# Final adds by ScalarE and accumulating DMA, a softmax chain on undivided exponentials, and last scans in quarters

### What is the reference?

```python
def _gn(v, G=32, eps=1e-5): ...   # group norm over groups of 4 channels

def conv(x, Wa, ba, Wp, bp, temp, denom_bias):      # x: (64, 128, 64, 25)
    w = einsum('nctv,oc->notv', x, Wa) + ba          # to (N, 8 heads, 1600, 16)
    w_sq = w * w
    denom = maximum(cumsum(w_sq, axis=2), 1e-12)
    tmp = sum(w_sq / denom + denom_bias, axis=-1) * temp
    Pi = softmax(tmp, axis=2)                        # over the 1600 positions
    dots = cumsum(w_sq * Pi[..., None], axis=2) / (cumsum(Pi, axis=2) + 1e-8)[..., None]
    y = -(w * Pi[..., None]) / (1.0 + dots)
    y = einsum('nctv,oc->notv', y, Wp) + bp + res    # res is the normed x
    return relu(y)

x = x + conv(_gn(x), ...)
```

### What was edited?

Three things change. First, the final step of images 0 to 6 is relu(projection + bias + rstd x) on ACT into w; x itself is stored to the output by plain DMAs early on, and a DMA issued by POOL adds each half of w onto it. Image 7 keeps the step on DVE. Second, the softmax chain no longer divides the exponentials by their sum: PE copies them with a shifted column and a start column into one row in PSUM, one DVE scan sums them, one operation each makes U and the inverse row, and the sum comes in as the scale of ACT's Ln (through a new small copy, "sigma"). Third, the addend and scan of images 5 to 7 go in quarters of 400 positions, with inverse in columns from 0 and rho in columns from 512 of the PSUM unit, so that one can be written while the other is read. The order lists are new.

```diff
-FINAL_ON_ACT = []
+FINAL_ON_ACT = [0, 1, 2, 3, 4, 5, 6]
 
 LEFT_UNIT_FROM = 4
+FINE = [5, 6, 7]
...
+        inv.4.1 rmax.7 proj.3.1 rho.4.1 sums.7 res.4.0 rho.5.0 inv.5.0 res.4.1 inv.5.1 zero.4.1.1 rho.5.1
+        inv.5.2 zero.4.1.1 rho.5.2 inv.5.3 proj.4.0 rho.5.3 inv.6.0 proj.4.1 rho.6.0 inv.6.1 res.5.0 rho.6.1
+        inv.6.2 res.5.1 rho.6.2 inv.6.3 zero.5.1.2 rho.6.3 proj.5.0 inv.7.0 rho.7.0 proj.5.1 inv.7.1 rho.7.1
+        res.6.0 inv.7.2 rho.7.2 res.6.1 proj.6.0 inv.7.3 proj.6.1 rho.7.3 res.7.0 res.7.1 proj.7.0 proj.7.1
...
+        lng.3 lnc.7.0 exph.5 expg.3 relu.2.1 expc.7.0 exph.6 lnc.7.1 sigma.5 expc.7.1 relu.3.0 sigma.6 exph.7
+        relu.3.1 lng.4 expg.4 sigma.7 relu.4.0 lng.5 relu.4.1 expg.5 lng.6 relu.5.0 expg.6 relu.5.1 lng.7.0
+        expg.7.0 relu.6.0 relu.6.1 lng.7.1 expg.7.1
...
+        b.4.1 maxh.7 ebias.7 scan.4.1 d.7 u.7 ru.7 b.5.0 invrow.7 scan.5.0 b.5.1 scan.5.1 b.5.2 scan.5.2 b.5.3
+        scan.5.3 b.6.0 scan.6.0 b.6.1 scan.6.1 b.6.2 scan.6.2 b.6.3 scan.6.3 b.7.0 scan.7.0 b.7.1 scan.7.1 b.7.2
+        scan.7.2 b.7.3 scan.7.3 y.7.1 final.7.0 final.7.1
...
+        addo.1.1 lo.4 addo.2.0 y.3.0 rhorow.5 addo.2.1 rest.5 y.3.1 lo.5 addo.3.0 rhorow.6 rest.6 lo.6 addo.3.1
+        rhorow.7 rest.7 lo.7 y.4.0 y.4.1 addo.4.0 addo.4.1 y.5.0 y.5.1 addo.5.0 y.6.0 y.6.1 y.7.0 addo.5.1
+        addo.6.0 addo.6.1
...
+        storex.0 storex.1 out.0.0 out.0.1 out.0.2 stack.0 storex.2 out.1.0 out.1.1 out.1.2 storex.3 stack.1
...
+        row = [t[:, ROW_AT:ROW_AT + SIX + 2] for t in head_ps]
...
+            def store_x(n):
+
+                sp.wait_ge(x_loaded[n], 16)
+                sp.dma_start(out_v[n, :, :], xt[n][:, :]).then_inc(x_stored[n], 16)
...
-                one(soft_at(n, SIXTEENTHS, SIXTEENTHS + 1), mat["same"], esum[:, n:n + 1])
-                one(soft_at(n, SIXTEENTHS + 1, SIXTEENTHS + 2), mat["before"], esum[:, n:n + 1])
-                one(soft_at(n, SIXTEENTHS + 2, SIXTEENTHS + 3), mat["shift"], E[:, n % 2, SIX - 1:SIX]).then_inc(sums_ps, 1)
-
-            def spread(n, which, h, done):
-
-                for j in (2 * h, 2 * h + 1):
-                    for q in range(PER_QUARTER):
-                        start = j % 2 * QUARTER + q * SIX
+                i, ends = n % 2, E[:, n % 2, SIX - 1:SIX]
+                nc.tensor.matmul(row[i][:, 0:1], mat["before"], esum[:, n:n + 1], start=True, stop=False,
+                                 skip_group_check=True)
+                nc.tensor.matmul(row[i][:, 0:1], mat["unshift"], ends, start=False, stop=True, skip_group_check=True)
+                one(row[i][:, 1:2], mat["shift"], ends)
+                one(soft_at(n, SIXTEENTHS, SIXTEENTHS + 1), mat["share"], esum[:, n:n + 1])
+                one(row[i][:, 2:SIX + 2], mat["ident"], E[:, i, :]).then_inc(sums_ps, 1)
+
+            def spread(n, which, q, done):
+
+                quarters = [q] if n in FINE else [2 * q, 2 * q + 1]
+                for j in quarters:
+                    for p in range(PER_QUARTER):
+                        if n in FINE:
+                            start = (0 if which else BANK) + p * SIX
+                        else:
+                            start = j % 2 * QUARTER + p * SIX
                         for lo, hi in pieces(start, start + SIX):
                             at = which * SIX + lo - start
                             row = upper(stack[n % 2][:, j, at:at + hi - lo])
-                            last = nc.tensor.matmul(scan_unit[:, lo:hi], sel_sb[:, q, :], row, start=True, stop=True,
+                            last = nc.tensor.matmul(scan_unit[:, lo:hi], sel_sb[:, p, :], row, start=True, stop=True,
                                                     skip_group_check=True)
                 last.then_inc(done, 1)
 
-            def inverse(n, h):
-                if h == 0:
+            def inverse(n, q):
+                if q == 0:
                     pe.wait_ge(stacked[n], 16)
-
-                if n or h:
-                    pe.wait_ge(g_done, 2 * n + h)
-                spread(n, 1, h, inv_ps)
-
-            def rho(n, h):
-                pe.wait_ge(b_done, 2 * n + h + 1)
-                spread(n, 0, h, rho_ps)
+                if n in FINE and (q or n - 1 in FINE):
+                    pe.wait_ge(b_done, before_step(n, q))
+                elif n or q:
+                    pe.wait_ge(g_done, before_step(n, q))
+                spread(n, 1, q, inv_ps)
+
+            def rho(n, q):
+                if n in FINE:
+                    pe.wait_ge(stacked[n], 16)
+                    pe.wait_ge(g_done, before_step(n, q))
+                else:
+                    pe.wait_ge(b_done, before_step(n, q) + 1)
+                spread(n, 0, q, rho_ps)
...
+            def sum_of_channel(n):
+
+                act.wait_ge(inv_done, n + 1)
+                act.activation(sigma[:, n:n + 1], soft_at(n, SIXTEENTHS, SIXTEENTHS + 1), ACT.Copy).then_inc(sigma_done, 1)
+
             def ln_g(n, h=None):
-                act.wait_ge(g_done, upto(n, h))
-                act.activation(cut(gt[n], h), cut(gt[n], h), ACT.Ln, scale=LN_SCALE).then_inc(lng_done, halves(h))
...
-            def add_x(n, h):
-
+            def add_out(n, h):
                 pool.wait_ge(relu_done, finals(n, h, True))
-                pool.tensor_tensor(cut(wt[n], h), cut(wt[n], h), cut(xt[n], h), ALU.add).then_inc(x_added, 1)
-
-            steps = {"addx": add_x, "rstd1": one_plus_rstd, "biaso": bias_of_out, "resid": residual_matrix, "y": y, "rhorow": rho_row,
+                if h == 0:
+                    pool.wait_ge(x_stored[n], 16)
+                pool.dma_start(cut(out_v[n], h), cut(wt[n], h), accum_op=ALU.add).then_inc(added, 16)
...
-            def sum_reciprocal(n):
+            def sum_of_e(n):
+
                 dve.wait_ge(sums_ps, n + 1)
-                dve.reciprocal(rsum[:, n:n + 1], soft_at(n, SIXTEENTHS, SIXTEENTHS + 1)).then_inc(rsum_done, 1)
-
-            def probabilities(n):
-                i = n % 2
-                dve.wait_ge(rsum_done, n + 1)
-                dve.tensor_scalar(P[i], E[:, i, :], rsum[:, n:n + 1], FLOOR, ALU.mult, ALU.max).then_inc(p_done, 1)
-                dve.tensor_scalar(d_start[:, n:n + 1], soft_at(n, SIXTEENTHS + 1, SIXTEENTHS + 2), rsum[:, n:n + 1],
-                                  CUM_EPS, ALU.mult, ALU.add).then_inc(d_start_done, 1)
-
-                dve.tensor_scalar(p_before[i], soft_at(n, SIXTEENTHS + 2, SIXTEENTHS + 3), rsum[:, n:n + 1],
-                                  rows_sb[:, 2:3], ALU.mult, ALU.max).then_inc(p_before_done, 1)
-
-            def sum_of_p(n):
-
-                i = n % 2
-                dve.wait_ge(p_done, n + 1)
-                dve.wait_ge(d_start_done, n + 1)
-                dve.tensor_tensor_scan(D[:, i, :], P[i], E[:, i, :], d_start[:, n:n + 1], ALU.add,
+                dve.tensor_tensor_scan(D[:, n % 2, :], row[n % 2], idle[:, 0:SIX + 2], 0.0, ALU.add,
                                        ALU.bypass).then_inc(d_done, 1)
 
             def product_u(n):
                 i = n % 2
                 dve.wait_ge(d_done, n + 1)
-
                 if n >= 2:
                     dve.wait_ge(rho_done, n - 1)
-                dve.tensor_tensor(U[:, i, 1:SIX + 1], P[i], D[:, i, :], ALU.mult).then_inc(u_done, 1)
-                dve.wait_ge(p_before_done, n + 1)
-                dve.tensor_scalar(U[:, i, 0:1], p_before[i], d_start[:, n:n + 1], None,
-                                  ALU.mult).then_inc(u_first_done, 1)
+                dve.scalar_tensor_tensor(out=U[:, i, :], in0=row[i][:, 1:SIX + 2], scalar=FLOOR, in1=D[:, i, 1:SIX + 2],
+                                         op0=ALU.max, op1=ALU.mult).then_inc(u_done, 1)
...
-                dve.tensor_tensor(parts[i][:, 0, SIX:2 * SIX], P[i], ru[:, i, :], ALU.mult).then_inc(inv_done, 1)
-
-            def addend(n, h):
-
-                if h == 0:
+                dve.scalar_tensor_tensor(out=parts[i][:, 0, SIX:2 * SIX], in0=row[i][:, 2:SIX + 2], scalar=FLOOR,
+                                         in1=ru[:, i, :], op0=ALU.max, op1=ALU.mult).then_inc(inv_done, 1)
+
+            def scan_cols(n, q):
+                wide = TV // scan_steps(n)
+                return q * wide, (q + 1) * wide
+
+            def addend(n, q):
+                lo, hi = scan_cols(n, q)
+                if q == 0:
                     dve.wait_ge(ratio_done, upto(n, 1))
-                dve.wait_ge(inv_ps, 2 * n + h + 1)
-                dve.scalar_tensor_tensor(out=half(gt[n], h), in0=half(gt[n], h), scalar=1.0, in1=scan_unit[:, 0:HALF],
-                                         op0=ALU.add, op1=ALU.mult).then_inc(b_done, 1)
-
-            def scan(n, h):
-                dve.wait_ge(rho_ps, 2 * n + h + 1)
-                dve.wait_ge(b_done, 2 * n + h + 1)
-                if h:
-                    dve.wait_ge(g_done, 2 * n + 1)
-                dve.tensor_tensor_scan(half(gt[n], h), scan_unit[:, 0:HALF], half(gt[n], h),
```

(114 more changed lines are left out.)

39 lines of the change are left out of this document (12 added, 27 removed).

### Where does the old version spend its time?

The page is one execution under the profiler, slowest core; times in us unless marked ns, Lnnn a source line. Parts: engine busy times, 40 slices in busy tenths (PEclk is TensorE's granted clock), DMA queues, the critical chain, the costliest instruction groups (busy, mean ns, idle before and its releaser), DMA issues.

```text
span 173.4 us, 3283 instructions; the slowest of 8 cores (171.0 to 173.4 us)
## 1 busy us (share of the span) xinstructions
PE 145.6 (84%) x1014; PEld 99.8 (58%) x1014; DVE 143.9 (83%) x231; ACT 87.8 (51%) x117; POOL 50.2 (29%) x61
## 2 busy tenths in 40 slices
PE   6988978888989899989887797977795899898990
PEld 5866756565765677655654464536463466546540
DVE  0547978999999999999997998999996686694952
ACT  2024388599868756354690698657017006035230
POOL 0001020320026063452008076003932630806600
PEclk9995799999999999999999999999997899999999
DMA  4999990000001233221340016222116236204044
GB/s 136 261 306 323 331 330 30 2 0 0 4 0 31 60 100 89 83 75 56 85 191 4 2 33 219 83 86 103 49 41 247 73 95 214 87 10 189 0 189 189
DMA packets 6960, 19.08 MB, mean 110 GB/s; under 512 B 544, under 2 KB 3744, under 8 KB 6944
## 3 DMA queue, kind: packets, MB, share of 16 engines
q1 hardware_dynamic: 6944, 18.89, 33.0%
HBM read 9.87 MB, written 9.01 MB: 109 GB/s over the span
## 4 chain that ended last, share of the span: by engine, by line
PE 27%; ACT 20%; issue 19%; DVE 19%; DMA 7%; POOL 4%; DVEq 1%; SPq 0%; ACTq 0%; POOLq 0%
PE w_unit L390 9%; DVE g L761 7%; PE out_unit L473 4%; ACT g L551 4%; DMA early_sb<-in_first 4%; ACT cum L535 4%; POOL w L615 3%; PE out_unit L464 3%; ACT g L547 3%; PE head_ps L327 3%; ACT w L526 3%; ACT cum L531 3%; DVE cum L679 3%; DVE cum L664 2%; DVE w L769 2%
## 5 line engine op out<-in xcount | busy, mean ns | idle before, releaser
L615 POOL TENSOR_TENSOR w<-w,g 128x799 f32<-128x799 f32 (+1 forms) x15 | 28.0, 1880 | 35.6 <-ACT g L551 35.1
L761 DVE TENSOR_TENSOR_SCAN g<-scan_unit,g 128x800 f32<-128x800 f32 x16 | 29.6, 1847 | 4.0 <-PE scan_unit L430 3.8
L390 PE MATMUL w_unit<-x,wa_scaled 128*128 128x512 f32 (+1 forms) x64 | 26.8, 544 | 6.7 <-ACT w L526 3.1
L547 ACT ACTIVATE g<-g 128x1600 f32<-128x1600 f32 (+2 forms) x10 | 12.7, 1268 | 30.6 <-DVE g L761 30.6
L327 PE MATMUL head_ps<-idle 128*128 128x224 f32 x92 | 23.7, 402 | 1.8 <-DVE idle L630 1.6
L520 ACT ACTIVATE g<-w_unit,bias_w 128x800 f32<-128x800 f32 x16 | 14.8, 924 | 19.6 <-PE w_unit L390 13.3
L430 PE MATMUL scan_unit<-stack,sel 96*128 96x100 bf16 (+2 forms) x288 | 17.8, 204 | 6.8 <-DVE g L761 3.5
L430 PEld LDWEIGHTS scan_unit<-stack,sel 96*128 96x128 bf16 x288 | 14.7, 98 | 14.4 <-issue 12.1
L651 DVE BATCH_NORM_STATS2 bn<-x 128x6 f32<-128x400 f32 x32 | 16.1, 563 | 8.1 <-DMA x<-in_x 8.1
L464 PE MATMUL out_unit<-x,residual 128*128 128x512 f32 (+2 forms) x48 | 20.2, 546 | 2.2 <-DVE w L769 2.0
L390 PEld LDWEIGHTS w_unit<-x,wa_scaled 128*128 128x128 f32 x64 | 11.7, 200 | 17.3 <-issue 17.1
(11 more groups left out here) (74 smaller groups left out, 201.7 us busy)
## 6 DMA issues: line engine op xcount, KB each, us to landing
x<-in_x SPq DMA_DIRECT2D x7, 800.0 KB, 16.0
out<-w SPq DMA_DIRECT2D x7, 800.0 KB, 3.6
bounce<-parts SPq DMA_DIRECT2D x24, 100.0 KB
stack<-bounce SPq DMA_DIRECT2D x8, 300.0 KB, 3.1
...
```

The source lines that it names most:

```text
L390: last = nc.tensor.matmul(w_unit[:, lo:hi], wa_scaled[n][:, :], xt[n][:, h * HALF + lo:h * HALF + hi], start=True, stop=True)
L547: act.activation(cut(gt[n], h), cut(gt[n], h), ACT.Ln, scale=LN_SCALE).then_inc(lng_done, halves(h))
L615: pool.tensor_tensor(cut(wt[n], h), cut(wt[n], h), cut(gt[n], h), ALU.mult).then_inc(y_done, 1)
L761: dve.tensor_tensor_scan(half(gt[n], h), scan_unit[:, 0:HALF], half(gt[n], h), gt[n][:, HALF - 1:HALF] if h else 1.0, ALU.mult, ALU.add).t ...
```

### What were the times without the change?

| | |
|---|---|
| median of 3 runs | 174.67 us |
| profiled execution, its own time | 174.94 us |
| its span on the slowest core (others 171.0 and up) | 173.4 us |
| PE busy | 145.6 us (84%) |
| DVE busy | 143.9 us (83%) |
| ACT busy | 87.8 us (51%) |
| POOL busy | 50.2 us (29%) |
| DMA moved | 19.08 MB, mean 110 GB/s |

### What happened to the run time?

The kernel now needs 2.6% more time.

The changed kernel takes 179.27 us (median of five runs, 178.51 to 182.52) against 174.67 us: 1.0256 times the time before, 95% interval 1.0224 to 1.0288. Forecast were 159.5 us, at most 168.

What follows compares the result with a forecast made beforehand. DVE was taken to bound the kernel first, then a round trip between DVE and PE. The sum was 174.7 - 11 - 7 + 3.5 = 160.2 us, a little less for late finals: 159.5 us, range 151.5 to 168.

Steps and rivals of the forecast that it cites:

- 0.5 us, for landing late at the end: Output of the kernel: adding DMAs may land late, 0.5 us given back.
- The 11 us credited for DVE's lighter load: 40 to 130 us: final adds and five small chain operations, 16.4 us, leave a hardly idle DVE; 11 us credited.
- The 7 us for the quarters: Addends and scans of images 5 to 7: 31.8 us in halves become 24 to 25 in quarters, 7 less.
- the prediction had allowed 0.7 us: Behind 140 us: finals of images 4 to 6 leave DVE's queue, taking the sum from 160.2 to 159.5 us.
- The 3 us to be given back: Kernel's end: relus 6.0 and 6.1 precede the last Ln on ACT, starting it some 3 us after the scan.
- the strongest way to the slower side: Every image: POOL's adding DMAs hold up its y products and parts, x stores small transfers; 176 us, slower 0.05.

### Why was the prediction wrong?

The kernel became 2.6% slower because its output is finished by adding DMAs. With the addition alone taken out, x stores and POOL's halves kept, it took 170.4 us; with it, 179.3. The prediction gave these DMAs 0.5 us, for landing late at the end. That is the step that failed: it priced them by their own late landing alone, and nothing else of the kernel was let feel them. It put the x stores at nothing; they came to 2.9 us by the medians, an amount that the intervals leave open.

**What an add costs.** In the DMA queues, 14 plain halves issued by POOL took 9.1% of the 16 engines' 164.1 us, and 14 adding halves of the same bytes 21.9% of 174.9 us (core 1 each time): 1.1 us against 2.7 us of all 16 engines for each half, with 64 more packets. The Trainium skill, "DMA: Bandwidth & Descriptors", section "Rules for kernel authors", says that an accumulate reads its destination and writes it later; the trace's longer occupancy and its additional packets agree with that, while the HBM read figure of the profile's page stands at 10.00 MB with and without adding and does not show the read.

**Who pays for it.** Two things. First, each image's softmax factors go through memory in small transfers (parts, then a stack of 300 KB), and the scans cannot start before. With adds in flight three stack transfers on core 1's critical chain took 4.35, 4.64 and 5.57 us; in the kernel without adds two stood there, of 3.22 and 2.97 us. PE's waits for the stack grew from 3.0 to 7.7 us there. Adding for images 0 to 3 alone, whose adds fall beside these transfers, put the first quarter addend at 138.0 us instead of 129.3 and the time at 177.0 us. Second, the last stores of 400 KB took 5.1 and 5.6 us beside the late adds instead of 2.4 and 3.0; adding for images 4 to 6 alone left the addend at 129.9 us and put the time at 174.0 us; no adds at all gave 170.4 us. The same page of the Trainium skill, section "Issuing engines are not separate DMA queues", says that DMAs started by different engines run on the same 16 DMA engines and interleave; that is what these transfers, issued by SP, show beside POOL's adds. Whether the small transfers lose their time in the DMA engines or in memory, no run separates.

**The clock made it worse.** In the changed kernel PE's waits for a stack on core 1, 3.2 us up to 83.5 us and 3.0 us up to 118.0 us, are followed by matmuls at a low granted clock. The two stretches (columns: PE, PEld, DVE, ACT, POOL, then granted clock, DMA share, GB/s) read

```profile
82.00:90.00 8.00, 6.52 (x37) 6.32 (x38) 5.57 (x3) 3.19 (x4) 4.22 (x3) 0.57 0.34 102
118.00:126.00 8.00, 8.00 (x34) 5.65 (x35) 4.25 (x6) 0.96 (x2) 3.57 (x4) 0.50 0.50 88
```

In the kernel without adds PE waited 1.5 us each time, up to 83.5 and 114.0 us, and the like stretches read

```profile
82.00:90.00 8.00, 6.42 (x54) 5.35 (x54) 6.03 (x8) 6.66 (x10) 6.17 (x5) 1.00 0.24 70
114.00:122.00 8.00, 7.68 (x69) 5.27 (x70) 5.35 (x8) 2.92 (x6) 4.67 (x6) 0.79 0.28 92
```

A clock of 0.50 is the lower of its two levels, 1.2 GHz, all the way. Behind the stack that landed at 117.7 us both sets of four matmuls, for the residual and the projection, took 2.79 us; in the kernel without adds the first also took 2.79, the second 1.42 us. All the work from that landing to ACT's relu took 9.5 us against 6.9, and the work from the landing at 83.2 us to ACT's next squares (L549) 10.4 against 7.9 us from the landing at 83.3. So of the 8.1 us by which the addend 5.0 came later on core 1, about 5.2 lie in matmuls at a lower clock and about 3 in longer transfers. Against the kernel that adds for images 4 to 6 alone, whose core 1 runs level with the changed one up to 74.5 us, it is 3.7 of 7.5 us. A late transfer is paid once as a wait and once in slower matmuls, and here the second half of the bill was no smaller than the first. On the other cores the clocks lie closer: from 78 to 94 us it was 0.79 on seven of eight cores with the adds, 0.89 on six of eight without. The order in time is shown, the cause of each fall is not: on this core the clock fell to 0.60 from 110 to 118 us in the kernel with plain stores by SP too, where no DMA wait stands in the chain, and it stood at 1.00 there in the kernel before.

**The 11 us credited for DVE's lighter load.** The prediction took 11 us off for work that leaves DVE. DVE did lose 15.0 us of busy time, and the estimate of what that is worth was still too large. With plain stores by SP and no x stored, so without the cost of the adds, the first quarter addend came 4.4 us earlier than before (127.6 against 132.1), and the gain was already there at the third image's first addend (81.8 against 86.3). Behind it DVE was no longer what the rest waited for: from 100 to 120 us it was busy 15.3 of 20 us in that kernel, 19.4 in the kernel before (core 1 of both, in this order; columns as above):

```profile
100.00:120.00 20.00, 17.38 (x140) 11.36 (x138) 15.31 (x23) 13.61 (x18) 8.08 (x8) 0.83 0.32 101
...
100.00:120.00 20.00, 17.34 (x122) 10.66 (x120) 19.39 (x27) 15.64 (x17) 6.84 (x5) 1.00 0.32 113
```

What the rest waited for was PE: in that kernel's chain on core 1, of the 45.6 us from 82 to 127.6 us about 36 were matmuls and 0.6 DVE's. DVE's full rows in the profile had been read as if the other engines would follow all the way, though in the page before DVE is busy 83% of the span and makes up 19% of the chain that ended last:

```profile
PE 27%; ACT 20%; issue 19%; DVE 19%; DMA 7%; POOL 4%; DVEq 1%; SPq 0%; ACTq 0%; POOLq 0%
```

How much of the 4.4 us is due to the final steps and how much to the new softmax chain, no run separates.

**The 7 us for the quarters.** The prediction took 31.8 us for images 5 to 7 in halves and 24 to 25 in quarters, and credited quarters with the difference. On core 1 these steps took 30.2 us before and 25.9 us after, and 25.9 to 26.0 us on the core read of every kernel with quarters and without these final steps on DVE; over the eight cores the gain was 3.8 to 5.9 us, 5.9 on core 2, whose 31.8 us were used and where the first scan had waited 1.6 us for PE. So the forecast of the new length was close and the credit too large. Nor is all of it the quarters': with the quarters kept and the final steps back on DVE the twelve steps took 28.6 us on core 1. By that run's order of steps 1.6 us are due to the quarters and 2.7 to the final steps that left, for which the prediction had allowed 0.7 us.

**The 3 us to be given back** because two relus stand on ACT ahead of the last Ln did not come there: on core 1 that Ln began at 163.41 us, right behind the last scan's end at 163.32. The last quarter itself waited instead, 1.8 us ahead of its addend, for PE with residual and projection work queued before it. From last scan to end the kernel with plain stores needed 9.1 us, 0.4 more than before.

So the sum with the sizes measured on core 1 reads: 4.4 for DVE's load, 4.4 for the quarters together with the final steps that left DVE, 0.4 given back, which is 8.4 us gained (171.0 to 162.6 us); then the route of the output takes 12.3 back (162.6 to 174.9), of which 1.5 come with the x stores and POOL's issuing (to 164.1) and 10.8 with the adding itself. Core 1 was the shortest of its kernel at 164.1 us (the others 164.6 to 168.8), so it puts the stores low and the adding high; by the medians they are 3.8 and 8.9 us.

The prediction had named adding DMAs that hold things up as the strongest way to the slower side, at 176 us, with 5% for a slower kernel. It put their hold on POOL's own queue, and a delay of the small transfers on the x stores. With plain halves POOL issued at the same places for 167.5 us against 166.6 with SP's stores, so waiting in POOL's queue is at most a small part; an adding issue is longer, 922 ns against 582, but in the critical chain of the changed kernel's core 1 POOL's issues stand only twice, for 0.1 and 0.3 us. The small transfers were the right place, but it was the adds far more than the x stores that delayed them.
